# Self attention: the next batch's norm is modulated on VectorE and rounded on GpSimd instead of on ScalarE, and one rotary split stands three steps later

**Profile.** One profiled execution on the slowest core, in us unless ns is written; L12 is line 12 of the kernel. 1 busy time (PEld: TensorE's weight loads), 2 busy tenths in 40 slices (PEclk: granted clock), 3 DMA queues, 4 the chain that ended last, 5 costly groups with the idle time before them and its releaser, 6 DMA issues. The chain is left out here.

```text
span 2708.2 us, 45389 instructions
## 1 busy us (share of the span) xinstructions
PE 2485.3 (92%) x13712; PEld 1858.5 (69%) x13712; DVE 1555.7 (57%) x4076; ACT 1262.4 (47%) x2712; POOL 999.8 (37%) x1234
## 2 busy tenths in 40 slices
PE   7789999768999999999998699999699999999997
PEld 4367676456776767767675467776478888888886
DVE  3168787556666566666665377777455424442442
ACT  1155555248687777868777345454241111111110
POOL 0024444336666566665665224444301101110111
PEclk9889999979999999999999889999899999999999
DMA  9511221243232332323232212212232001100100
GB/s 274 147 64 57 79 76 57 76 132 93 77 86 73 95 98 62 106 67 93 71 93 79 67 56 69 97 66 85 73 115 78 20 31 50 51 19 32 50 35 16
DMA packets 129476, 207.43 MB, mean 77 GB/s; under 512 B 39902, under 2 KB 40671, under 8 KB 129263
## 3 DMA queue, kind: packets, MB, share of 16 engines
q1 hardware_dynamic: 119023, 171.36, 22.0%
q0 software_dynamic: 10240, 33.56, 3.3%
HBM read 115.87 MB, written 38.65 MB: 57 GB/s over the span
## 5 line engine op out<-in xcount | busy, mean ns | idle before, releaser
L1374 DVE CUSTOM_DVE_ANT_0 s_scores<-s_ps_score,s_mask_add 128x512 f32<-128x512 f32 x512 | 334.3, 687 | 276.6 <-PE s_ps_score L1443 273.0
L1258 POOL TENSOR_SCALAR s_probs<-s_probs,s_inv 128x512 f32<-128x512 f32 x512 | 348.4, 693 | 310.6 <-DVE s_inv L1381 309.2
L1301 ACT ACTIVATE s_probs<-s_scores,s_low_score 128x512 f32<-128x512 f32 x512 | 366.1, 717 | 83.0 <-DVE s_low_score L1374 64.2
L1623 ACT ACTIVATE m_hid<-m_ps_hid,m_b 128x512 f32<-128x512 f32 x128 | 88.3, 690 | 572.8 <-PE m_ps_hid L104 535.5
L1310 ACT COPY s_probs_t<-s_ps_turn 128x512 f32<-128x512 f32 x512 | 271.5, 581 | 138.6 <-PE s_ps_turn L1453 138.6
L798 POOL TENSOR_TENSOR x_probs<-x_probs,x_inv 128x308 f32<-128x308 f32 x256 | 194.7, 764 | 328.1 <-DVE x_inv L906 326.5
L1453 PEld LDWEIGHTS s_ps_turn<-ident,s_probs 128*128 128x128 f32 x2048 | 236.1, 143 | 109.2 <-issue 58.0
L1453 PE MATMUL s_ps_turn<-ident,s_probs 128*128 128x128 f32 x2048 | 275.7, 279 | 37.3 <-ACT s_probs_t L1310 37.3
L850 ACT ACTIVATE x_probs<-x_scores 128x308 f32<-128x308 f32 x256 | 118.0, 461 | 333.3 <-DVE x_scores L916 332.2
L1651 DVE CAST m_hh<-m_hid 128x512 fp32r<-128x512 f32 x128 | 54.3, 424 | 371.9 <-ACT m_hid L1623 371.9
L1595 POOL TENSOR_TENSOR m_res<-m_res,m_gated 128x512 f32<-128x512 f32 x32 | 41.4, 1295 | 486.0 <-DVE m_gated L1664 485.4
(11 more groups left out here) (165 smaller groups left out, 5356.1 us busy)
## 6 DMA issues: line engine op xcount, KB each, us to landing
s_stack<-s_high_part SPq DMA_DIRECT2D x512, 64.0 KB, 2.0
x_after_cross<-x_res POOLq DMA_DIRECT2D x64, 256.0 KB, 2.3
norm_x<-x_after_cross SPq DMA_DIRECT2D x16, 1024.0 KB, 8.0
s_stack<-s_with_cos SPq DMA_DIRECT2D x256, 64.0 KB, 2.0
p_w<-L_xcond_adaLN_W SPq DMA_DIRECT2D x9, 1024.0 KB, 14.5
norm_x<-x SPq DMA_DIRECT2D x8, 1024.0 KB, 5.4
x_res<-x SPq DMA_DIRECT2D x8, 1024.0 KB, 5.1
s_res<-x_after_cross SPq DMA_DIRECT2D x8, 1024.0 KB, 6.8
```

What stands on the lines that cost most here:

```text
L1258: pool.tensor_scalar(tile, tile, inv[:, n % PR:n % PR + 1], 0.0, ALU.mult, ALU.add).then_inc(probs_done.sem, 1)
L1301: act.activation(probs[:, n % PR, :], scores[:, n % 2, :], ACT.Exp, bias=low_score[:, n % PR:n % PR + 1], scale=-1.0, accum_out=sums[:, n ...
L1374: dve.tensor_tensor_reduce(scores[:, n % 2, :], score_ps[n % 2][:, :], mask_add[:, 2 * half + n % 2, :], 1.0, BIG, ALU.add, ALU.min, low_s ...
```

**Starting point.**

| what | value |
| --- | --- |
| time, median of 3 | 2710.63 us (2708.88 to 2711.36) |
| the profiled execution: its time, its span | 2709.89 us, 2708.2 us |
| busy in the span | PE 92%, PEld 69%, DVE 57%, ACT 47%, POOL 37% |
| mean granted TensorE clock | 0.96 |
| first and last modulation on ScalarE (L1285) | at 546.5 and 1345.6 us, 32 of them |
| mask of one score tile on VectorE (L1374), 900 to 1500 us | 687 ns, and 83 ns for reading the row limit |
| exponential of one tile on ScalarE (L1301), 900 to 1500 us | 717 ns, and 189 ns for reading its sum |
| PSUM copy of one transposed tile on ScalarE (L1310), 900 to 1500 us | 581 ns |
| TensorE busy from 800 to 1400 us, in three stretches of 200 us | 188.56, 193.16 and 190.60 us |

**Computes.**

```python
x_norm = _ln(x, norm1_w) * (1 + sc_msa) + sh_msa
q, k, v = split(x_norm @ qkv_W)              # 16 heads of 32
q, k = _apply_rope(q, cos, sin), _apply_rope(k, cos, sin)
a = softmax(where(mask, q @ k.T * scale, min))
x = x + g_msa * ((a @ v) @ attn_out_W)
```

**Patch.** For each of the four chunks, `full = dense * scale + shift` goes from ScalarE to VectorE, and the rounding `xh = full` from ScalarE to GpSimd. The remainder `xl`, always on VectorE, moves one step later, from steps 15 to 18 to steps 16 to 19. The split of tile 7 goes from step 17 to step 20. The shared counter `act_dense` becomes two, `norm_full` on VectorE and `value_out` on ScalarE.

```diff
-SPLIT_NOW = {0: 2, 1: 3, 8: 4, 9: 5, 16: 6, 17: 7}
+SPLIT_NOW = {0: 2, 1: 3, 8: 4, 9: 5, 16: 6, 20: 7}
...
 # GpSimd
+            def norm_out(b, ch, prev):
+                wait_apart(pool, norm_full.sem, norm_full.at(b, ch + 1))
+                pool.tensor_copy(xh[:, ch, :], full[:, ch % 2, :]).then_inc(nm.high.sem, 1)
...
 # ScalarE
-            def norm_out(b, ch, prev):
...
-                act.wait_ge(dense_mm.sem, dense_mm.at(b, ch + 1))
-                act.wait_ge(nm.low.sem, nm.low.at(b, ch - 1))
-                act.activation(full[:, ch % 2, :], dense[ch % 2][:, :], ACT.Identity, bias=bf["mod"][:, 1, ch, :],
-                               scale=bf["mod"][:, 0, ch, :]).then_inc(act_dense.sem, 1)
-                act.wait_ge(act_dense.sem, act_dense.at(b, ch + 1))
-                act.copy(xh[:, ch, :], full[:, ch % 2, :]).then_inc(nm.high.sem, 1)
...
 # VectorE
             def norm(b, n):
                 if not (is_first(b)):
                     norm_in(b, n, mod)
-                if n - 1 in TURN_AT:
-                    ch = TURN_AT.index(n - 1)
+                if n - 2 in TURN_AT:
+                    ch = TURN_AT.index(n - 2)
                     dve.wait_ge(nm.high.sem, nm.high.at(b, ch + 1))
                     dve.tensor_tensor(xl[:, ch, :], full[:, ch % 2, :], xh[:, ch, :].bitcast(F32), ALU.subtract).then_inc(nm.low.sem, 1)
+
+            def norm_out(b, ch, prev):
...
+                if ch >= 2:
+                    dve.wait_ge(nm.low.sem, nm.low.at(b, ch - 1))
+                dve.wait_ge(dense_mm.sem, dense_mm.at(b, ch + 1))
+                dve.tensor_scalar(full[:, ch % 2, :], dense[ch % 2][:, :], bf["mod"][:, 0, ch, :], bf["mod"][:, 1, ch, :],
+                                  ALU.mult, ALU.add).then_inc(norm_full.sem, 1)
```

More of the change, by code:

```diff
@@ L1062, in self_phase @@
         dense_mm = count("dense_mm", 16)
-        act_dense = count("act_dense", 8)
+        norm_full, value_out = count("norm_full", KC), count("value_out", KC)
         cos_done, shuffled = count("cos_done", 8), count("shuffled", 8)
@@ L1186, in load_x @@
             def load_x(b):
-                wait_apart(sp, act_dense.sem, act_dense.at(b, KC - 8))
+                wait_apart(sp, norm_full.sem, norm_full.at(b, 0))
                 sp.dma_start(bf["x"][:, :, :], row(src, b)).then_inc(nm.x_in.sem, 16)
@@ L1209, in entry @@
                 else:
-                    sp.wait_ge(act_dense.sem, act_dense.at(B, KC - 8))
+                    sp.wait_ge(norm_full.sem, norm_full.at(B, 0))
                     sp.wait_ge(stored.sem, stored.at(0, TT))
@@ L1266, in project_out @@
                 pool.dma_start(row(dst, b)[:, t, :], res[:, t, :]).then_inc(stored.sem, 16)
-            schedule(pool, nothing, 1, nothing, tail, nothing, nothing, nothing, dense_out, norm_in, norm, nothing, nothing, nothing, project_out)
+            schedule(pool, nothing, 1, nothing, tail, nothing, nothing, nothing, dense_out, norm_in, norm, norm_out, nothing, nothing, project_out)
             pool.wait_ge(stored.sem, stored.at(B - 1, TT))
@@ L1272, in _ @@
         def _(act):
-            for q in (act_dense, exped, turned_out, att_out):
+            for q in (value_out, exped, turned_out, att_out):
                 act.sem_inc(q.sem, q.credit)
-            def norm_out(b, ch, prev):
[L1277 to L1282, removed]
-                act.wait_ge(dense_mm.sem, dense_mm.at(b, ch + 1))
-                act.wait_ge(nm.low.sem, nm.low.at(b, ch - 1))
-                act.activation(full[:, ch % 2, :], dense[ch % 2][:, :], ACT.Identity, bias=bf["mod"][:, 1, ch, :],
-                               scale=bf["mod"][:, 0, ch, :]).then_inc(act_dense.sem, 1)
-                act.wait_ge(act_dense.sem, act_dense.at(b, ch + 1))
-                act.copy(xh[:, ch, :], full[:, ch % 2, :]).then_inc(nm.high.sem, 1)
             def dense_out(b, kind, t, par):
@@ L1293, in dense_out @@
                     act.wait_ge(dense_mm.sem, dense_mm.at(b, u + 1))
-                    act.copy(vals[par][:, t, :], dense[u % 2][:, :]).then_inc(act_dense.sem, 1)
+                    act.copy(vals[par][:, t, :], dense[u % 2][:, :]).then_inc(value_out.sem, 1)
             def head(b, s):
@@ L1316, in attended_out @@
                 act.copy(att[:, slot // 2, half:half + S // 2], att_ps[:, 0:S // 2]).then_inc(att_out.sem, 1)
-            schedule(act, lambda a, b: wt.high(act, a, b), LAG, head, tail, nothing, attended_out, nothing, dense_out, nothing, nothing, norm_out, nothing, nothing, nothing)
+            schedule(act, lambda a, b: wt.high(act, a, b), LAG, head, tail, nothing, attended_out, nothing, dense_out, nothing, nothing, nothing, nothing, nothing, nothing)
         @block.vector
         def _(dve):
-            for q in (cos_done, shuffled, qk_high, qk_low,
+            for q in (norm_full, cos_done, shuffled, qk_high, qk_low,
                       masked, inverted, gated_done):
@@ L1339, in norm_in @@
                     of = 0 if isinstance(b, int) and b == B else b
-                    mod_copy(dve, nm, bf, mod, of, b, act_dense, act_dense.at(b, KC - 8))
+                    mod_copy(dve, nm, bf, mod, of, b, norm_full, norm_full.at(b, 0))
                 if n in APPLY_AT:
@@ L1346, in norm @@
                     norm_in(b, n, mod)
-                if n - 1 in TURN_AT:
-                    ch = TURN_AT.index(n - 1)
+                if n - 2 in TURN_AT:
+                    ch = TURN_AT.index(n - 2)
                     dve.wait_ge(nm.high.sem, nm.high.at(b, ch + 1))
                     dve.tensor_tensor(xl[:, ch, :], full[:, ch % 2, :], xh[:, ch, :].bitcast(F32), ALU.subtract).then_inc(nm.low.sem, 1)
+            def norm_out(b, ch, prev):
+                if ch == 0:
+                    dve.wait_ge(nm.mod_done.sem, nm.mod_done.at(b, 1))
+                    if prev is None:
+                        dve.wait_ge(mask_done, 1)
+                    else:
+                        dve.wait_ge(added.sem, added.at(prev, 0))
+                if ch >= 2:
[3 more added lines that the diff above has]
+                                  ALU.mult, ALU.add).then_inc(norm_full.sem, 1)
             def dense_out(b, kind, i, par):
@@ L1388, in project_out @@
                 dve.tensor_tensor(gated[:, t % 2, :], out_ps[:, :], gate[:, :], ALU.mult).then_inc(gated_done.sem, 1)
-            schedule(dve, weights, 1, head, tail, nothing, nothing, nothing, dense_out, norm_in, norm, nothing, qk_split, nothing, project_out)
+            schedule(dve, weights, 1, head, tail, nothing, nothing, nothing, dense_out, norm_in, norm, norm_out, qk_split, nothing, project_out)
         @block.tensor
@@ L1401, in dense_free @@
                     pe.wait_ge(shuffled.sem, shuffled.at(b, i + 1 if u >= 2 else i + 1 - 2 * NG))
+                elif kind == "norm":
+                    pe.wait_ge(norm_full.sem, norm_full.at(b, i + 1))
                 else:
-                    pe.wait_ge(act_dense.sem, act_dense.at(b, i + 1 if kind == "norm" else KC + i + 1))
+                    pe.wait_ge(value_out.sem, value_out.at(b, i + 1))
             def norm(b, n):
@@ L1458, in attend @@
                 if slot == 0:
-                    pe.wait_ge(act_dense.sem, act_dense.at(b, 8))
+                    pe.wait_ge(value_out.sem, value_out.at(b, KC))
                 pe.wait_ge(turned_out.sem, turned_out.at(b, 2 * HG * (slot + 1)))
```

**After the run.** Slower: a run takes 1.4% more time than it did.

The changed kernel took 2745.76 us (median of four runs, 2743.88 to 2752.03), beside 2710.18 us before: 35.6 us more, a ratio of 1.0138 with a 95% interval of 1.0125 to 1.0151. The profiled execution of after took 2747.1 us with a span of 2745.4 us, 37.2 us above the span before. Beside the experiments the kernel before ran seven times, with a median of 2708.69 us; one of the seven took 3234.83 us at a granted clock of 0.74, and the ratios leave it out.

The account below looks back on a forecast made before the run. TensorE was taken to bound the self attention nearly everywhere, except steps 16 to 18, where ScalarE was full. Seven batches at 0.6 us gave 4 us slower, 2714 us, with a range of 2702 to 2724.

Parts of the forecast that it names:

- ScalarE sets the pace of steps 15 to 18 before.: Self attention, steps 16 to 18: ScalarE busy 3.47 of each 3.50 us; the change takes 1.41 us per chunk off it.
- The modulation costs VectorE 0.54 to 0.69 us.: Per chunk, estimated from the nearest rows; a VectorE step then holds about 2.8 to 3.2 us, near ScalarE's bare 3.0.
- The rounding fits on GpSimd.: Rounding of each chunk, moved from ScalarE: GpSimd was said to have room for it; no cost was given.
- The last remainder behind the masks of step 19 lets the projection start about 0.6 us later per batch, 4 us in all.: Step 19: TensorE idles about 2 us, the remainder ends near 1348.5, and seven batches lose 0.6 us each, 4 us.
- TensorE's clock.: Way to be faster: no clock fall after the shorter stretch, VectorE at ScalarE's bare pace; 1.5 us per batch, 2700 us.
- The split that leaves step 17 gives 1.1 us back, and costs nothing elsewhere.: Split of tile 7 leaving step 17: gives VectorE, already full in the first stretch, 1.1 us back; no other cost counted.
- The norm of batch 0 changes by under 1 us.: Norm of the first batch, which stands alone: a change of under 1 us was claimed.

**Why the prediction was wrong.**

The largest part of the 35.6 us comes from two places in the schedule, and the rest from the exchange of engines. The last remainder, moved to step 19, holds TensorE up at the start of the next projection: with that remainder alone taken one step earlier the kernel took 2723.65 us, 22.1 less. And the split of tile 7, moved to step 20, makes VectorE wait at step 23 for the copies of that tile: with that alone added to the kernel before it took 2725.1 us, 16.4 more than the 2708.69 beside it. The two overlap: the split put back alone gives only 9.8 us (2735.98), because its 1.1 us of VectorE then delays the last remainder, and with both put back the kernel took 2722.97 us, 22.8 less. The 14.3 us that are left above the kernel before come with the exchange itself, and are accounted for only in part. VectorE, with the modulation, now sets the pace of steps 16 to 18, and takes 73.5 us for them over seven batches where ScalarE took 71.4; and GpSimd's first rounding starts late.

- **ScalarE sets the pace of steps 15 to 18 before.** Right: it was busy for 98% of the time between the first masks of steps 15 and 19. With its 1.41 us per chunk gone, the masks of step 19 follow those of step 14 in 114.1 us over seven batches instead of 122.5, 1.2 us sooner per batch; the prediction had 0.9.
- **The modulation costs VectorE 0.54 to 0.69 us.** Too low: it took 801 ns. Both bounds came from operations that read SBUF (542 and 691 ns), and this one reads PSUM. The Trainium skill, "VectorE: DVE Perf Modes", section "Why PSUM operands drop a tier", says that a PSUM operand holds fp32 to the basic rate because VectorE has one read port there; by that the readers of PSUM, the mask of 687 ns and the cosine product of 689, were nearer rows than the 542. The trace agrees in the direction, 801 ns from PSUM beside 543 from SBUF for the same kind of operation, but 801 is above those readers too, and why stays open.
- **The rounding fits on GpSimd.** Right in its duration, 609 ns beside 619 on ScalarE. The Trainium skill, "GPSIMD Engine Reference", section "Engine selection", calls operations of one input on GpSimd roughly line-rate; the trace agrees roughly, as VectorE's own rounding of such a tile takes 422 ns. But the rounding isn't free for VectorE. In step 16 it meets VectorE's rounding of tile 6, which took 0.67 to 0.77 us in six of seven batches, where it took 0.42 before; that is 1.8 us on the engine that now sets the pace.
- **The last remainder behind the masks of step 19 lets the projection start about 0.6 us later per batch, 4 us in all.** The mechanism was right, and this term was mis-sized. From the first mask of step 19 to the projection it is now 2.2 us per batch (15.1 over seven), where it was nothing. Set against the 1.2 us won ahead of it, that alone is 1.0 us per batch. The prediction then took TensorE to run at its pace of before from there, and it didn't: from the projection's first matmul to the next step's mask it took 47.0 us instead of 42.9, because 26.4 us of it ran at half clock, 18.0 before. Together steps 14 to 20 cost 11.0 us, where 4 were forecast.
- **TensorE's clock.** The prediction named the clock only as a way to be faster. Over steps 14 to 19 it stood at the lower level for 41.0 us in seven batches, in the trace before and in the one after, but after the change more of that lies behind the projection's start, where TensorE is the bound. In one batch the granted clock was 0.50 for 7 us from just ahead of the projection, the lower of its two levels (1.2 of 2.4 GHz), and matmuls took 0.63 us instead of 0.39. In the steps ahead TensorE had been partly idle, and right before the projection it stood 1.85 us. The wait doesn't start every fall: in four of seven batches the clock was down when the projection began, in three it fell within its first matmuls; but in all seven it was down at the sixth. With the remainder one step earlier three batches of seven ran those steps at 1.00, and steps 14 to 20 took 157.0 us instead of 176.3. The Trainium skill, "TensorE: Matmul & The Clock Gate", section "What's actually happening", says that the clock has just two levels and follows how busy the array has lately been; the matmuls of 0.63 and 0.39 us agree.
- **The split that leaves step 17 gives 1.1 us back, and costs nothing elsewhere.** This is the step that failed. The prediction counted what leaves step 17 and didn't ask what waits for tile 7 to leave its buffer. After the split come twelve copies, issued one by one in 7.5 us (1387.25 to 1394.72 in batch 6), and only when the last has landed may VectorE write the next batch's tile 1 over it. Before, they were issued by 1356.88, well ahead of that product at 1360.31; now VectorE waited 4.61 us. Steps 22 to 27 went from 109.2 to 126.6 us, 17.4 in all, the largest single term, and absent from the forecast.
- **The norm of batch 0 changes by under 1 us.** It became 3.3 us longer, from 12.17 to 15.52 us between the first transpose and the projection. GpSimd waits for the rotary table at the head of its program, which was harmless while it had no part in the norm. With that wait moved to the table's first use the stretch took 12.20 us, though the kernel took 2747.87 us in its one run, no less than the changed one: steps 14 to 20 took 7.0 us more there, at a lower granted clock.

So the forecast of 2714 us left out 17.4 us at step 23, 7 us in steps 14 to 20 and some 3 us at the start. The last mask of the self attention comes 34.2 us late; the 3 us between that and the span's 37.2 arise in the later phases, where the kernels are the same, and the traces of the experiments differ there by as much; this part stays open. With both moves undone (2722.97) the exchange is still not faster than before. Steps 14 to 20 take 5.5 us more: 1.1 up to the mask of step 19, where VectorE is busy for 99% of steps 16 to 18 as ScalarE was before; 0.6 from there to the projection; and 3.8 behind the projection's start, with the clock at its lower level for 26.0 us beside 18.0. The start takes 4 us more. These are readings of single traces, and two traces of kernels that are the same in steps 14 to 20 differed there by 7 us, so only the 14.3 us of the whole kernel is firm. Why the clock falls later there stays open, and no run separated VectorE's longer modulation from it.

**What to carry to other kernels.**

An instruction that is moved later frees its engine for a while, but everything behind it moves too: before moving it, follow its buffer to the next writer and count the transfers that stand between them. Work that gates the bounding engine belongs ahead of the step's other work in program order, since a wait of 2 us ahead of TensorE can be paid again at half clock: in one batch 1.27 us of idle time came with 2.00 us of slower matmuls. Taking work off the busiest engine gains nothing when the next one in line becomes as busy; here VectorE was at 98 to 99% in its place. And an engine that gets new work also brings the waits that stand at the head of its program.

**What the runs showed of the hardware that was not expected.**

VectorE's modulation with a scale and a shift per partition took 801 ns from PSUM for 128x512 fp32, while the tensor product from PSUM (the cosine product) took 688.

VectorE's instructions on SBUF alone took longer beside some of GpSimd's. Its rounding of a 128x512 tile of queries or keys took 414 to 424 ns in the 29 cases of the changed kernel in which GpSimd did nothing meanwhile, and 672 to 767 in the six that fell on GpSimd's rounding. The last remainder took 0.69 us in batch 6 and 0.91 in four of the seven batches, where GpSimd's row scaling ended 0.38 us into it. Masks and cosine products, which read PSUM, took their 0.69 us either way. For the tile of step 16, before and after:

```profile
989.35 0.42 DVE L1365 CAST s_high_part<-s_with_cos 128x512 fp32r<-128x512 f32 x1
...
1003.77 0.60 POOL L1244 CAST s_xh<-s_full 128x512 fp32r<-128x512 f32 x1
...
1003.98 0.68 DVE L1368 CAST s_high_part<-s_with_cos 128x512 fp32r<-128x512 f32 x1
```

In kernels whose steps 14 to 19 are the same, the granted clock over those steps ranged from 0.80 to 0.93 between batches and traces, and the stretch up to step 20 summed to 176.3 us over seven batches in one and 183.3 in the other; a difference of a few us in one trace says nothing here.
